# Numbering expert chunks at their first token, inside the routing rounds of pass 4 of a graph network kernel

## The chip, the cores and the metric

One core of a Trainium2 chip runs the whole program. The metric is the device time of one execution, in microseconds; the median of the runs shown is compared.

## What is computed

Four graph layers follow each other on 6250 nodes of 256 features and 106250 edges; each result is added to its input and normalised. The third layer ends in a mixture of experts, and that is the part that matters here:

```python
x = gc + (feats @ W_res + b_res)
logits = x @ Wg + bg                        # 64 experts
vals, idx = jax.lax.top_k(logits, 2)
gates = jax.nn.softmax(vals, axis=-1)
...
rank = jnp.arange(N * TOP_K) - offs[e_s]    # place of the token among its expert's
valid = rank < CAP                          # CAP = 1024
...
h1 = jax.nn.gelu(jnp.einsum('ecd,edh->ech', h, w1) + b1[:, None, :], approximate=False)
h2 = jnp.einsum('ech,ehd->ecd', h1, w2) + b2[:, None, :]
...
return jnp.zeros((N, D), x.dtype).at[tok_s].add(g_s[:, None] * y_s)
```

## The kernel before

The nodes lie in 49 tiles of 128 rows. Six passes run over the edges (pass 0 the first layer, 1 to 3 the second, 4 the third, 5 the last). A pass adds up, for each target tile, the rows of its source nodes. Sparse tiles get theirs by indirect DMAs (POOL, L2308), each 128 rows, and products with one-hot pick matrices (VectorE L2981, TensorE L2381); 22 dense tiles are products with stored blocks (L2405), spread over the first 150 of pass 4's 162 gather steps. Every engine walks through the same list of steps, and at step g it does, in the order of the tiles, what EVENTS names for g. In pass 4 a tile whose sum ends at step e has: at e+1 its operand (Z, VectorE, L3252), e+2 transposes (T, TensorE), e+3 the layer's products (L, L2523), e+4 the finish (F, VectorE, L3269, writes the row tile HN), e+5 the gate transposes (GT, L2532), whose copy is ScalarE's, e+6 the gate's products (G, L2550, with ranks behind them), e+7 the routing (LG, VectorE, route). Tiles end mostly three steps apart, so one step holds the routing of a tile, the finish of the next and the operand of the one after it, in this order.

A routing round picks the best two of 64 logits for each token of a tile and writes two one-hot rows per token (OHS). Ranks have to follow the order of the tokens, and the tiles don't end in order; RANKED says how many tiles are ranked before each of the 50 rounds. For a ranked tile TensorE multiplies the one-hots with a triangle and adds the counts of the tiles before it (L2540 to L2542); VectorE multiplies the result with each one-hot (ranked, L3323) and sums it (positions, L3314 to L3317) to a rank, and its low seven bits, the lane.

After pass 4 the counts of the experts become numbers of chunks of 128 tokens and, by a triangle product, the offset of each expert's first chunk (L3432 to L3445); each token looks its offset up (L3450, L3453), which gives its chunk. To list the rows of each chunk, each of the 98 pairs (tile, choice) has two lane one-hots that carry the row's number in a low and a high part (lane_one_hots, L3359 and L3360, made from step 150 on, as many as are known) and a chunk one-hot (L3468, 24 buffers); TensorE adds their products up (L2606, L2607). From the sums comes the index tile IDXC (L3470, L3471). POOL gathers 120 chunks of expert inputs by it (L2324), SP loads the weights of the chunks' experts (L2225 to L2229) as it reads the expert numbers ET, and TensorE multiplies them (L2618 to L2637). Before that SP loads the first biases behind s_route, and it waits for s_inv once, behind the weights of chunk 0, to load the edge bins.

Of the kernel before, what the change touches and what calls it, by code (L numbers as in the profile page):

```python
# [6 lines left out]
D = 256  # L7
P = 128
# [20 lines left out]
NE = 64  # L29
# [1412 lines left out]
OHN = 24  # L1442
PAIRS = 6
# [14 lines left out]
def gnn(nc, a, out):  # L1458
# [4 lines left out]
    with ctx:  # L1463
# [71 lines left out]
        ET = TZT[:, 0:MC].bitcast(i32)  # L1535
        nchb, trii, onesl, real = TM1[:, 0:P], TM1[:, P:2 * P], TZ[:, 0:P], tri[:, LAST:LAST + 1]
# [74 lines left out]
        s_rk = sem("rank_products_done")  # L1611
# [146 lines left out]
        LT, TOP, OFFB = scratch(NE), scratch(NE), scratch(NE // 2, bf16)  # L1758
        RMUL = scratch(3 * 2 * NE)
        OHLO, OHHI = (HH[:, n * NT * P:(n + 1) * NT * P].bitcast(bf16) for n in range(2))  # L1760
        OHC5 = pick[:, 512:512 + OHN * P // 2].bitcast(bf16)
        LOOK = [Hb[:, n * GW // 2:(n + 1) * GW // 2].bitcast(bf16) for n in range(2)]
# [165 lines left out]

        def lanes_at(g):

            free = range(DSTEPS, STEPS[4])
            made = 0
            for step in free:
                known = 2 * max([RANKED[p + 1] for p in range(NT) if SEQ[4][p][0] + OFFSETS[4]["LG"] < step] + [0])
                more_made = min(made + PAIRS, known)
                if step == g:
                    return range(made, more_made)
                made = more_made
            return range(made, 2 * NT) if g >= STEPS[4] else range(0)
# [104 lines left out]
        def _(sp):  # L2044
# [162 lines left out]
            sp.wait_ge(s_route, 3)  # L2207
# [68 lines left out]
        def _(pool):  # L2276
# [49 lines left out]
            pool.wait_ge(s_route, 4)  # L2326
# [23 lines left out]
        def _(pe):  # L2350
# [161 lines left out]
            def layer(k, q):  # L2512
# [7 lines left out]
                if n:  # L2520
                    pe.wait_ge(s_u, n)
                for i, (v, m, b) in enumerate(pairs):
                    last = mm(bank(layer_bank(k), D), v, wmat(m, b), start=i == 0, stop=i == len(pairs) - 1)  # L2523
                last.then_inc(s_mm, 1)

            def gate_transposes(p):
# [4 lines left out]
                for b in range(2):  # L2531
                    last = nc.tensor.transpose(bank(3, P, b * P), HN[:, o + b * P:o + (b + 1) * P], ident[:, :])  # L2532
                last.then_inc(s_gate, 1)

            def ranks(p):
# [3 lines left out]
                for i, t in enumerate(range(RANKED[p], RANKED[p + 1])):  # L2539
                    mm(bank(7, NE, NE * (i + 1)), trib[:, :], one_hot_of(0, t), start=True, stop=False)  # L2540
                    mm(bank(7, NE, NE * (i + 1)), trib[:, :], one_hot_of(1, t), start=False, stop=False)
                    last = mm(bank(7, NE, NE * (i + 1)), onesb[:, :], earlier(t), start=False, stop=True)  # L2542
                return last

            def gate(p):
# [6 lines left out]
                last.then_inc(s_lg, 1)  # L2552

# [41 lines left out]
            pe.wait_ge(s_route, 1)  # L2595
            mm(bank(7, 1)[0:NE, :], CNT[:, 0:NE], ones[:, 0:1], start=True, stop=True).then_inc(s_rk, 1)

            pe.wait_ge(s_route, 2)
            mm(bank(7, NE, 64), nchb[0:NE, :], tri[0:NE, 0:NE], start=True, stop=True)
            mm(bank(7, 1, 192)[0:NE, :], trii[0:NE, 0:NE], col[0:NE, 1:2], start=True, stop=True).then_inc(s_rk, 1)  # L2600
            pe.wait_ge(s_gap, 2)
            mm(bank(7, MC, 256)[0:1, :], ones[0:NE, 0:1], pick[0:NE, 0:MC], start=True, stop=True).then_inc(s_rk, 1)
            for n in range(2 * NT):
                pe.wait_ge(s_ohc, n + 1)
                c = OHC5[:, n % OHN * P:(n % OHN + 1) * P]
                mm(bank(0, P), OHLO[:, n * P:(n + 1) * P], c, start=n == 0, stop=n == 2 * NT - 1, skip_group_check=True)  # L2606
                mm(bank(1, P), OHHI[:, n * P:(n + 1) * P], c, start=n == 0, stop=n == 2 * NT - 1, skip_group_check=True).then_inc(s_inv, 1)  # L2607
# [83 lines left out]
        def _(act):  # L2691
# [245 lines left out]
        def _(dve):  # L2937
# [237 lines left out]
            def background(k, g):  # L3175
# [26 lines left out]
                if k == 4:  # L3202
                    if g == DSTEPS:
# [392 lines left out]
```

## Time and profile before

| what | value |
|---|---|
| median of 3 runs | 5506.02 us (5499.32 to 5506.60) |
| profiled execution, its own time | 5507.88 us |
| its span | 5506.1 us |
| TensorE busy, matmuls | 4942.4 us, 90% |
| VectorE busy | 3844.2 us, 70% |
| POOL busy | 3530.8 us, 64% |
| TensorE's granted clock, mean | 0.951 |

The busy times are sums over the six passes and the experts, which have different limits; a busy TensorE is not a TensorE at its peak. Times in the rows are counted from the start of the span.

### The profile page before, as it was taken

Reading aid. Unit: us, or ns where it says so; the run is one execution under the profiler, and the core shown is the slowest. Engines: PE = TensorE matmul, PEld = TensorE weight load, DVE = VectorE, ACT = ScalarE, POOL = GpSimd, SP = SyncE. Lnnn points to the kernel's source line nnn. Section 1 sums busy time; section 2 is a strip of 40 time slices with the busy share of each in tenths; the row PEclk is TensorE's granted clock in tenths of the full one; section 3 lists DMA queues with packets and bytes.
Section 4 is the critical chain, followed back from the end, with each engine's and each line's share of the span. In section 5 each row is a group of like instructions: output and inputs, shape, how many; then the busy total and the mean of one; then the engine's idle time right before and its main releaser. Section 6 shows DMA issues by size and latency. Waiting matters only on the chain. (4 is left out here: it accounts for less than half of the span.)

```text
span 5506.1 us, 106122 instructions
## 1 busy us (share of the span) xinstructions
PE 4942.4 (90%) x36731; PEld 4211.8 (76%) x36731; DVE 3844.2 (70%) x14012; ACT 1701.0 (31%) x4819; POOL 3530.8 (64%) x3579
## 2 busy tenths in 40 slices
PE   5989897699998999969999799996899967999997
PEld 3878775488886888858888688885788844787775
DVE  6888889288786888848888444447788746555554
ACT  3888886211111111112222100000333312333332
POOL 6666667577775766656777666663434353777776
PEclk9999998799998999989999899997999967999998
DMA  6444444788888888897777877773999953444443
GB/s 167 146 144 142 143 155 155 221 239 241 240 243 263 234 235 235 237 294 217 231 233 229 270 208 207 208 205 110 286 315 317 306 163 96 112 113 114 112 114 99
DMA packets 668660, 1101.18 MB, mean 200 GB/s; under 512 B 120122, under 2 KB 488888, under 8 KB 665020
## 3 DMA queue, kind: packets, MB, share of 16 engines
q0 software_dynamic: 202304, 595.06, 38.0%
q1 hardware_dynamic: 465818, 499.26, 28.2%
q8 instruction: 300, 4.92, 0.4%
q14 instruction: 238, 1.95, 0.1%
HBM read 964.50 MB, written 130.71 MB: 199 GB/s over the span
## 5 line engine op out<-in xcount | busy, mean ns | idle before, releaser
L2308 POOL DMA_INDIRECT ring<-planes,REC x1458 | 1398.7, 959 | 694.7 <-issue 425.1
L2405 PE MATMUL PS<-HH,more 128*128 128x256 bf16 (+1 forms) x6468 | 787.7, 274 | 43.1 <-DMA more<-dense_blocks 43.1
L2405 PEld LDWEIGHTS PS<-HH,more 128*128 128x128 bf16 x6468 | 631.4, 98 | 136.4 <-DMA more<-dense_blocks 43.9
L2384 PE MATMUL PS<-ring,pick 128*128 128x256 f32 x2106 | 582.3, 406 | 118.6 <-DMA ring<-table,REC 50.2
L2308 POOL DMA_INDIRECT ring<-in_x,REC x555 | 535.5, 965 | 237.1 <-issue 150.3
L2308 POOL DMA_INDIRECT ring<-table,REC x498 | 476.9, 958 | 229.3 <-issue 222.0
L2405 PE MATMUL PS<-HH,pick 128*128 128x256 bf16 (+1 forms) x4851 | 594.9, 274 | 15.1 <-DMA pick<-dense_blocks 15.1
L2381 PE MATMUL PS<-ring,pick 128*128 128x256 bf16 (+1 forms) x4374 | 572.8, 275 | 20.4 <-DMA ring<-planes,REC 18.4
L2308 POOL DMA_INDIRECT more<-planes,REC x486 | 465.0, 957 | 185.8 <-issue 125.7
L2384 PEld LDWEIGHTS PS<-ring,pick 128*128 128x128 f32 x2106 | 396.0, 199 | 235.8 <-DMA ring<-table,REC 75.0
L2405 PEld LDWEIGHTS PS<-HH,pick 128*128 128x128 bf16 x4851 | 473.3, 98 | 85.1 <-DMA pick<-dense_blocks 15.3
L2728 ACT ACTIVATE TZT<-PS 128x256 f32<-128x256 f32 (+1 forms) x294 | 133.4, 454 | 1194.6 <-PE PS L2499 1192.4
L2381 PEld LDWEIGHTS PS<-ring,pick 128*128 128x128 bf16 x4374 | 425.9, 98 | 91.2 <-DMA ring<-planes,REC 24.7
L2324 POOL DMA_INDIRECT ring<-second_outputs,ring x120 | 221.0, 1842 | 390.5 <-PE PS L2618 307.7
L2467 PE MATMUL PS<-HH 128*128 128x256 f32 x1960 | 468.3, 381 | 0.0
L2467 PEld LDWEIGHTS PS<-HH 128*128 128x128 f32 x1960 | 371.8, 191 | 50.7
L2427 PE MATMUL PS<-HH 128*128 128x256 f32 (+3 forms) x1550 | 353.2, 343 | 35.5 <-ACT HH L2775 12.4
L2981 DVE TENSOR_SCALAR pick<-ring,REC 128x128 bf16<-128x128 bf16 x1458 | 286.5, 275 | 132.1 <-PE PS L2381 129.2
L2806 ACT ACTIVATE HH<-iota,HH 128x128 bf16<-128x128 f32 (+1 forms) x884 | 302.1, 391 | 240.3 <-PE PS L2427 228.6
L2979 DVE TENSOR_SCALAR pick<-iota,REC 128x128 f32<-128x128 f32 x1053 | 305.9, 359 | 63.3 <-PE PS L2384 35.0
L3102 DVE TENSOR_SCALAR HH<-HH 128x256 f32<-128x256 f32 x312 | 122.1, 433 | 275.2 <-PE PS L2427 269.8
L2427 PEld LDWEIGHTS PS<-HH 128*128 128x128 f32 (+1 forms) x1550 | 233.8, 159 | 90.7 <-issue 28.0
(379 smaller groups left out, 9686.1 us busy)
## 6 DMA issues: line engine op xcount, KB each, us to landing
HH<-in_L_gnn_w SPq DMA_DIRECT2D x240, 512.0 KB, 5.8
more<-dense_blocks SPq DMA_DIRECT2D x440, 128.0 KB
pick<-dense_blocks SPq DMA_DIRECT2D x330, 128.0 KB
HH<-planes SPq DMA_DIRECT2D x64, 576.0 KB, 7.5
dense_blocks<-HH SPq DMA_DIRECT2D x22, 1568.0 KB, 6.2
planes<-pick SPq DMA_DIRECT2D x147, 192.0 KB
ring<-planes,REC POOLq DMA_INDIRECT x1458
table<-HN SPq DMA_DIRECT2D x147, 128.0 KB
```

The lines of the kernel that those rows point to most:

```text
L2308: pool.indirect_dma_start(slot_row(k, slot, 0, RP if dense else D), None, planes[k] if dense else tables[k], bass.IndirectOffsetOnAxis(ap= ...
L2324: pool.indirect_dma_start(XSB[c % MB], None, x2_dram, bass.IndirectOffsetOnAxis(ap=IDXC[:, c:c + 1], axis=0)).then_inc(s_xl[c % MB], 16)
L2381: last = mm(bank(j % 2, w), slot_pick(k, slot), slot_row(k, slot, PLANE_AT[m], w), start=c == 0 and m == 0, stop=c == WT - 1 and m == 2, s ...
L2384: last = mm(bank(j % 2, D), slot_pick(k, slot), slot_row(k, slot, 0, D), start=c == 0, stop=c == WT - 1)
L2405: last = mm(bank(5 + n % 2, w), block, plane(m, t, w), start=t == 0 and m == 0, stop=t == NT - 1 and m == 2, skip_group_check=True)
L2427: last = mm(bank(b, w, j * 2 * P), sources[slot][:, j * P:(j + 1) * P], targets[slot][:, j * 2 * P:j * 2 * P + w], start=True, stop=not ow ...
L2467: last = mm(bank(sums_bank(v), D), AW32[f % OWN][:, s % 4 * P:(s % 4 + 1) * P], tile(X, s), start=pos == 0 and s == sources[0], stop=pos = ...
L2728: fn(TZT[:, 0:w], bank(2, w), ACT.Copy).then_inc(s_zt, 1)
L2806: last = fn(to[:, j * P:(j + 1) * P], iota[:, :], ACT.Square, bias=lanes[:, 1, 2 * m + j:2 * m + j + 1], scale=-1.0)
L2979: last = v.tensor_scalar(p, iota[:, :], lo, we, ALU.is_equal, ALU.mult)
L2981: last = v.tensor_scalar(p, iotab, lo, None, ALU.is_equal)
L3102: last = v.tensor_scalar(WXD[fw % OWN][:, j * 2 * P:(j + 1) * 2 * P], iota1, BINS5[(u - ND) % 2][:, 0, c], BINS5[(u - ND) % 2][:, 3, c], A ...
```

## The change

Chunks get their numbers in the order in which they begin instead of expert by expert. Each routing round of pass 4 keeps, for every expert, how many ranks its open chunks hold (BOUND), the number of the open one (OPEN) and the last number given (LASTC); TensorE also makes the counts behind the tile (one more product in ranks), and where a count passes BOUND a new chunk begins and gets the next number. ranked grows from 2 to 15 instructions per tile, positions from 4 to 8 per round. positions then builds, at once, the three one-hots of each pair, in six buffers of 128 columns (LISTED) instead of whole arrays, and list_rows, called behind the gate of the next round, adds three products per pair to bank 3: low part, high part, and FIRST, which carries the expert's number for lane 0 of a chunk. The sums and look-ups behind pass 4 (two triangle products, offsets, LOOK) and the lane one-hots of the last steps go; ET comes out of the third product, so SP now waits for the end of the listing. The gate transposes move from bank 3 to the second half of bank 4, and the layer waits for their copy.

```diff
-OHN = 24
-PAIRS = 6
+LISTED = 6
...
+        FIRST = scratch(NT, bf16)
+        LASTC = scratch(1)
+        CMUL = HS[:, 0:3 * 2 * NE]
+        FRESH, OPEN = (HS[:, (6 + j) * NE:(7 + j) * NE] for j in range(2))
+        BEGUN, UPTO, STEP, CHOSEN = (TR[:, j * NE:(j + 1) * NE] for j in range(4))
+        BOUND = TU[:, 6 * NE:7 * NE]
+        LISTS = pick[:, SLOTS * P // 2:SLOTS * P // 2 + LISTED * P].bitcast(bf16)
+        OHLO, OHHI = ([LISTS[:, (2 * j + m) * P:(2 * j + m + 1) * P] for j in range(LISTED)] for m in range(2))
+        OHC5 = [TU[:, j * P // 2:(j + 1) * P // 2].bitcast(bf16) for j in range(LISTED)]
...
-        def lanes_at(g):
-
-            free = range(DSTEPS, STEPS[4])
-            made = 0
-            for step in free:
-                known = 2 * max([RANKED[p + 1] for p in range(NT) if SEQ[4][p][0] + OFFSETS[4]["LG"] < step] + [0])
-                more_made = min(made + PAIRS, known)
-                if step == g:
-                    return range(made, more_made)
-                made = more_made
-            return range(made, 2 * NT) if g >= STEPS[4] else range(0)
...
-            sp.wait_ge(s_route, 3)
+            sp.wait_ge(s_route, 1)
             sp.dma_start(B1R, a["L2_gnn_b1"]).then_inc(s_b1, 16)
...
+                if k == 4 and q:
+                    pe.wait_ge(s_gatec, q)
...
-                    last = nc.tensor.transpose(bank(3, P, b * P), HN[:, o + b * P:o + (b + 1) * P], ident[:, :])
+                    last = nc.tensor.transpose(bank(4, P, D + b * P), HN[:, o + b * P:o + (b + 1) * P], ident[:, :])
...
-                    last = mm(bank(7, NE, NE * (i + 1)), onesb[:, :], earlier(t), start=False, stop=True)
+                    mm(bank(7, NE, NE * (i + 1)), onesb[:, :], earlier(t), start=False, stop=True)
+                    last = mm(bank(7, NE, NE * (i + 4)), onesb[:, :], earlier(t + 1), start=True, stop=True)
                 return last
+
+            def list_rows(p):
+                for n in range(2 * RANKED[p], 2 * RANKED[p + 1]):
+                    if n == 0:
+                        for j in range(6):
+                            mm(bank(3, NE, j * NE), trib[:, :], earlier(0), start=True, stop=True)
+                    pe.wait_ge(s_ohc, n + 1)
+                    last = dict(start=False, stop=n == 2 * NT - 1, skip_group_check=True)
+                    mm(bank(3, P), OHLO[n % LISTED], OHC5[n % LISTED], **last)
+                    mm(bank(3, P, P), OHHI[n % LISTED], OHC5[n % LISTED], **last)
+                    mm(bank(3, P, D)[0:1, :], FIRST[:, n:n + 1], OHC5[n % LISTED], **last).then_inc(s_inv, 1)
...
+                if p:
+                    list_rows(p - 1)
...
-            pe.wait_ge(s_route, 1)
-            mm(bank(7, 1)[0:NE, :], CNT[:, 0:NE], ones[:, 0:1], start=True, stop=True).then_inc(s_rk, 1)
-
-            pe.wait_ge(s_route, 2)
-            mm(bank(7, NE, 64), nchb[0:NE, :], tri[0:NE, 0:NE], start=True, stop=True)
-            mm(bank(7, 1, 192)[0:NE, :], trii[0:NE, 0:NE], col[0:NE, 1:2], start=True, stop=True).then_inc(s_rk, 1)
-            pe.wait_ge(s_gap, 2)
-            mm(bank(7, MC, 256)[0:1, :], ones[0:NE, 0:1], pick[0:NE, 0:MC], start=True, stop=True).then_inc(s_rk, 1)
-            for n in range(2 * NT):
-                pe.wait_ge(s_ohc, n + 1)
-                c = OHC5[:, n % OHN * P:(n % OHN + 1) * P]
-                mm(bank(0, P), OHLO[:, n * P:(n + 1) * P], c, start=n == 0, stop=n == 2 * NT - 1, skip_group_check=True)
-                mm(bank(1, P), OHHI[:, n * P:(n + 1) * P], c, start=n == 0, stop=n == 2 * NT - 1, skip_group_check=True).then_inc(s_inv, 1)
+                list_rows(p - 1)
+            list_rows(ROUNDS - 1)
...
-                    if g == DSTEPS:
-                        dve.wait_ge(s_dq, QN * ND * 4)
-                    lane_one_hots(lanes_at(g))
...
-                V.link(v.tensor_reduce(RANK[:, c], RMUL[:, 0:n * NE].rearrange("p (n e) -> p n e", e=NE), AX.X, ALU.add))
+                by_expert = lambda b: b[:, 0:n * NE].rearrange("p (n e) -> p n e", e=NE)
+                v.tensor_reduce(CHUNK[:, c], by_expert(CMUL), AX.X, ALU.add)
+                V.link(v.tensor_reduce(RANK[:, c], by_expert(RMUL), AX.X, ALU.add))
+                v.tensor_scalar(CHUNK[:, c], CHUNK[:, c], -1.0, None, ALU.add)
                 V.link(v.tensor_scalar(RANKI[:, c], RANK[:, c], 0.0, None, ALU.add))
+                v.tensor_scalar(SELC[:, c], SEL[:, c], float(NE), None, ALU.add)
                 V.link(v.tensor_scalar(LANEI[:, c], RANKI[:, c], P - 1, None, ALU.bitwise_and))
-                v.tensor_copy(LANE5[:, c], LANEI[:, c])
+                V.link(v.tensor_copy(LANE5[:, c], LANEI[:, c]))
+                V.link(v.scalar_tensor_tensor(FIRST[:, c], LANE5[:, c], 0.0, SELC[:, c], ALU.is_equal, ALU.mult))
+                if lo == 0:
+                    for j in range(2):
+                        dve.wait_ge(s_pl[j], planes_stored(j, 4 * NT))
+                for i in range(2 * lo, 2 * hi):
+                    if i >= LISTED:
+                        dve.wait_ge(s_inv, i - LISTED + 1)
+                    lane = LANE5[:, i:i + 1]
+                    v.tensor_scalar(OHLO[i % LISTED], iotab, lane, lanei[:, :], ALU.is_equal, ALU.mult)
+                    v.tensor_scalar(OHHI[i % LISTED], iotab, lane, float(i // 2), ALU.is_equal, ALU.mult)
+                    v.tensor_scalar(OHC5[i % LISTED], iotab, CHUNK[:, i:i + 1], None, ALU.is_equal).then_inc(s_ohc, 1)
 
             def ranked(p):
                 last = None
                 for i, t in enumerate(range(RANKED[p], RANKED[p + 1])):
+                    rank, count = bank(7, NE, NE * (i + 1)), bank(7, NE, NE * (i + 4))
+                    v.tensor_tensor(FRESH, rank, BOUND, ALU.is_ge)
+                    V.link(v.scalar_tensor_tensor(BEGUN, count, float(CAP), BOUND, ALU.min, ALU.is_gt))
+                    V.link(v.tensor_tensor_scan(UPTO, BEGUN, BEGUN, 0.0, ALU.add, ALU.max))
+                    v.scalar_tensor_tensor(BOUND, BEGUN, float(P), BOUND, ALU.mult, ALU.add)
+                    V.link(v.scalar_tensor_tensor(STEP, UPTO, LASTC, OPEN, ALU.add, ALU.subtract))
+                    v.tensor_tensor(LASTC, LASTC, UPTO[:, NE - 1:NE], ALU.add)
+                    v.tensor_tensor(BEGUN, BEGUN, STEP, ALU.mult)
+                    V.link(v.tensor_tensor(CHOSEN, FRESH, STEP, ALU.mult))
+                    V.link(v.scalar_tensor_tensor(CHOSEN, CHOSEN, 1.0, OPEN, ALU.add, ALU.add))
+                    v.tensor_tensor(OPEN, OPEN, BEGUN, ALU.add)
+                    V.link(v.scalar_tensor_tensor(CHOSEN, rank, float(CAP), CHOSEN, ALU.is_lt, ALU.mult))
                     for s in range(2):
-                        last = v.tensor_tensor(RMUL[:, (2 * i + s) * NE:(2 * i + s + 1) * NE], one_hot_of(s, t), bank(7, NE, NE * (i + 1)), ALU.mult)
+                        v.tensor_tensor(RMUL[:, (2 * i + s) * NE:(2 * i + s + 1) * NE], one_hot_of(s, t), rank, ALU.mult)
+                        last = v.tensor_tensor(CMUL[:, (2 * i + s) * NE:(2 * i + s + 1) * NE], one_hot_of(s, t), CHOSEN, ALU.mult)
+                    V.link(last)
...
-            v.tensor_tensor(trii, tri[:, :], ident[:, :], ALU.add)
             v.tensor_copy(onesl, real.broadcast_to((P, P)))
-            v.tensor_copy(CNT[:, 0:NE], earlier(NT)).then_inc(s_route, 1)
-            dve.wait_ge(s_rk, 1)
-            V.link(v.tensor_scalar(coli[0:NE, 0:1], bank(7, 1)[0:NE, :], float(CAP), float(P - 1), ALU.min, ALU.add))
-            V.link(v.tensor_scalar(coli[0:NE, 1:2], coli[0:NE, 0:1], 7, None, ALU.arith_shift_right))
-            V.link(v.tensor_copy(col[0:NE, 1:2], coli[0:NE, 1:2]))
-            v.tensor_scalar(nchb[0:NE, :], ones[0:NE, :], col[0:NE, 1:2], None, ALU.mult).then_inc(s_route, 1)
-            v.tensor_scalar(OKAY, RANK, float(CAP), None, ALU.is_lt)
-            V.link(v.tensor_scalar(RANKI, RANKI, 7, None, ALU.arith_shift_right))
-            v.tensor_scalar(OKAY[:, 2 * NT - 2:], OKAY[:, 2 * NT - 2:], real, None, ALU.mult)
-            dve.wait_ge(s_rk, 2)
-            V.link(v.tensor_copy(col[0:NE, 2:3], bank(7, 1, 192)[0:NE, :]))
-            v.tensor_copy(OFFB, bank(7, NE, 64))
-            v.tensor_scalar(pick[0:NE, 0:P], iota[0:NE, :], col[0:NE, 2:3], None, ALU.is_ge)
-            v.tensor_scalar(pick[0:NE, P:MC], iota[0:NE, 0:MC - P], float(P), col[0:NE, 2:3], ALU.add, ALU.is_ge).then_inc(s_gap, 1)
-            dve.wait_ge(s_gap, 2)
             pairs = lambda b: b.rearrange("p (t s) -> p t s", s=2)
-            g3 = lambda b: b.rearrange("p (t e) -> p t e", e=NE)
-            for s in range(2):
-                last = v.tensor_tensor(g3(LOOK[s]), g3(OHS[s]), OFFB.unsqueeze(1).broadcast_to((P, NT, NE)), ALU.mult)
-            V.link(last)
-            for s in range(2):
-                last = v.tensor_reduce(pairs(SELC)[:, :, s], g3(LOOK[s]), AX.X, ALU.add)
-            V.link(last)
-            V.link(v.tensor_tensor(SELC, SELC, RANKI, ALU.add))
-            V.link(v.scalar_tensor_tensor(CHUNK, SELC, 1.0, OKAY, ALU.add, ALU.mult))
-            V.link(v.tensor_scalar(CHUNK, CHUNK, -1.0, None, ALU.add))
-            dve.wait_ge(s_rk, 3)
-            V.link(v.tensor_scalar(ET[0:1, :], bank(7, MC, 256)[0:1, :], float(NE - 1), None, ALU.min))
-            V.link(v.tensor_scalar(col[0:1, 5:6], bank(7, 1, 256 + MCR)[0:1, :], float(NE), None, ALU.not_equal))
+            v.tensor_scalar(OKAY, CHUNK, 0.0, None, ALU.is_ge)
+            V.link(v.tensor_scalar(col[0:1, 5:6], LASTC[0:1, :], float(MCR), None, ALU.is_ge))
             V.link(v.tensor_tensor(col[0:1, 6:7], col[0:1, 6:7], col[0:1, 5:6], ALU.add))
             v.tensor_scalar(FLAG[0:1, :], col[0:1, 6:7], 1.0, None, ALU.min).then_inc(s_flag, 1)
-            v.scalar_tensor_tensor(SELC, SELC, float(P), LANE5, ALU.mult, ALU.add).then_inc(s_route, 1)
-            lane_one_hots(lanes_at(STEPS[4]))
-            for n in range(2 * NT):
-                if n >= OHN:
-                    dve.wait_ge(s_inv, n - OHN + 1)
-                v.tensor_scalar(OHC5[:, n % OHN * P:(n % OHN + 1) * P], iotab, CHUNK[:, n:n + 1], None, ALU.is_equal).then_inc(s_ohc, 1)
             dve.wait_ge(s_inv, 2 * NT)
-            V.link(v.tensor_copy(SQ[:, 0:P], bank(0, P)))
-            v.scalar_tensor_tensor(IDXC, bank(1, P), float(P), SQ[:, 0:P], ALU.mult, ALU.add).then_inc(s_idx, 1)
+            V.link(v.tensor_copy(SQ[:, 0:P], bank(3, P)))
+            v.scalar_tensor_tensor(IDXC, bank(3, P, P), float(P), SQ[:, 0:P], ALU.mult, ALU.add).then_inc(s_idx, 1)
+            v.tensor_scalar(ET[0:1, :], bank(3, P, D)[0:1, :], float(NE - 1), None, ALU.min)
+            v.scalar_tensor_tensor(SELC, CHUNK, float(P), LANE5, ALU.mult, ALU.add).then_inc(s_route, 1)
```

## Rows read from the trace of the kernel before

**Rows 1.** Busy time by stretch: length, PE, PEld, DVE, ACT, POOL, granted clock, DMA share, GB/s

```profile
3300.00:3400.00 100.00, 100.00 (x875) 88.92 (x873) 44.21 (x209) 6.90 (x15) 68.63 (x73) 1.00 0.72 208
...
3770.00:3790.00 20.00, 10.13 (x54) 8.39 (x55) 18.72 (x93) 1.36 (x3) 14.81 (x16) 0.68 0.58 165
...
3900.00:3950.00 50.00, 47.95 (x475) 43.50 (x471) 42.62 (x107) 16.76 (x55) 22.70 (x11) 1.00 1.01 329
```

**Rows 2.** Waits from 3200 to 3760 us: total, times, longest

```profile
DVE HH L3323 <- PE PS L2542: 97.1, 25, 3.9
...
DVE HH L3340 <- PE PS L2550: 62.6, 17, 3.8
```

**Rows 3.** Timeline of VectorE in a round that ranks two tiles: start, length

```profile
3215.08 0.61 DVE L3323 TENSOR_TENSOR HH<-HH,PS 128x64 f32<-128x64 bf16 x4 [3.93 <-PE PS L2542]
3215.61 0.21 DVE L3340 TENSOR_TENSOR HH<-PS,BG 128x64 f32<-128x64 f32 x1
3215.86 0.42 DVE L3314 TENSOR_REDUCE HH<-HH 128x4 f32<-128x256 f32 x1
...
3216.80 0.21 DVE L3327 TENSOR_REDUCE HH<-HH 128x1 f32<-128x64 f32 x1
3217.05 0.29 DVE L3328 SCALAR_TENSOR_TENSOR HH<-HH,IM 128x64 f32<-128x64 f32 x1
...
3219.47 0.42 DVE L3269 TENSOR_TENSOR HN<-PS,VEC 128x256 f32<-128x256 f32 x1
```

**Rows 4.** Timeline of TensorE in that same round

```profile
3223.26 0.38 PE L2532 MATMUL PS<-ident,HN 128*128 128x128 f32 x2
...
3223.92 2.46 PE L2405 MATMUL PS<-HH,more 128*128 128x256 bf16 x21
3226.22 1.15 PE L2381 MATMUL PS<-more 128*128 128x256 bf16 x9
```

**Rows 5.** Groups by line and shape on VectorE: busy, mean ns, idle before

```profile
L3023 DVE TENSOR_TENSOR_SCAN HH<-HH,PS 128x931 f32<-128x931 f32 x49 | 102.6, 2093 | 1.7
...
L3468 DVE TENSOR_SCALAR pick<-ring,HH 128x128 bf16<-128x128 bf16 x98 | 16.0, 236 | 0.0
...
L3122 DVE TENSOR_TENSOR_SCAN REC<-REC 128x26 f32<-128x26 f32 x37 | 7.8, 212 | 1.3
```

**Rows 6.** Timeline of TensorE behind two long waits

```profile
2442.50 4.20 PE L2405 MATMUL PS<-HH,more 128*128 128x256 bf16 x21 [13.05 <-DMA more<-dense_blocks]
...
3788.74 0.69 PE L2532 MATMUL PS<-ident,HN 128*128 128x128 f32 x2 [4.87 <-DVE HN L3269]
...
3790.07 2.13 PE L2381 MATMUL PS<-ring,pick 128*128 128x256 bf16 x9
...
3792.86 0.24 PE L2542 MATMUL PS<-HH,onesb 128*128 128x64 bf16 x1
```

**Rows 7.** Timeline of VectorE at the end of pass 4 (routing and finish)

```profile
3783.78 0.34 DVE L3323 TENSOR_TENSOR HH<-HH,PS 128x64 f32<-128x64 bf16 x2
...
3788.26 0.42 DVE L3269 TENSOR_TENSOR HN<-PS,VEC 128x256 f32<-128x256 f32 x1
...
3797.39 0.34 DVE L3323 TENSOR_TENSOR HH<-HH,PS 128x64 f32<-128x64 bf16 x2
...
3809.11 0.34 DVE L3323 TENSOR_TENSOR HH<-HH,PS 128x64 f32<-128x64 bf16 x2
...
3823.74 0.35 DVE L3323 TENSOR_TENSOR HH<-HH,PS 128x64 f32<-128x64 bf16 x2 [0.98 <-PE PS L2542]
...
3829.22 0.34 DVE L3323 TENSOR_TENSOR HH<-HH,PS 128x64 f32<-128x64 bf16 x2
```

**Rows 8.** Timeline between pass 4 and the experts: SP and POOL

```profile
3847.96 0.40 SPq L2225 DMA_DIRECT2D HH<-in_L_gnn_w  x1
...
3864.03 0.39 SPq L2225 DMA_DIRECT2D HH<-in_L_gnn_w  x1
...
3864.85 0.94 POOL L2324 DMA_INDIRECT ring<-second_outputs,ring  x1 [74.50 <-DVE ring L3471]
```

More of the change, by code:

```diff
@@ L1534, in gnn @@
         G12 = sb("G12", 2 * NT)
-        ET = TZT[:, 0:MC].bitcast(i32)
-        nchb, trii, onesl, real = TM1[:, 0:P], TM1[:, P:2 * P], TZ[:, 0:P], tri[:, LAST:LAST + 1]
+        ET = TZT[:, 0:P].bitcast(i32)
+        onesl, real = TZ[:, 0:P], tri[:, LAST:LAST + 1]
         s_const = sem("constants_made")
@@ L1610, in gnn @@
         s_route = sem("route_steps_made")
-        s_rk = sem("rank_products_done")
         s_pr = sem("tiles_routed")
@@ L1757, in gnn @@
         RANKI, LANEI = (scratch(2 * NT, i32) for _ in range(2))
-        LT, TOP, OFFB = scratch(NE), scratch(NE), scratch(NE // 2, bf16)
+        LT, TOP = scratch(NE), scratch(NE)
         RMUL = scratch(3 * 2 * NE)
-        OHLO, OHHI = (HH[:, n * NT * P:(n + 1) * NT * P].bitcast(bf16) for n in range(2))
-        OHC5 = pick[:, 512:512 + OHN * P // 2].bitcast(bf16)
-        LOOK = [Hb[:, n * GW // 2:(n + 1) * GW // 2].bitcast(bf16) for n in range(2)]
+        FIRST = scratch(NT, bf16)
[7 more added lines that the diff above has]
+        OHC5 = [TU[:, j * P // 2:(j + 1) * P // 2].bitcast(bf16) for j in range(LISTED)]
         W1B = [Hb[:, j * 2048:j * 2048 + 1024] for j in range(MB)]
@@ L2325, in _ @@
                                         bass.IndirectOffsetOnAxis(ap=IDXC[:, c:c + 1], axis=0)).then_inc(s_xl[c % MB], 16)
-            pool.wait_ge(s_route, 4)
+            pool.wait_ge(s_route, 2)
             for j in range(MB):
@@ L2757, in gate_copy @@
                     act.wait_ge(s_lg, p)
-                fn(TM1[:, :], bank(3, D), ACT.Copy).then_inc(s_gatec, 1)
+                fn(TM1[:, :], bank(4, D, D), ACT.Copy).then_inc(s_gatec, 1)
             def block_copies(u, n):
@@ L3337, in route @@
                     dve.wait_ge(s_const, 3)
+                    v.memset(BOUND, 0.0)
+                    v.memset(OPEN, 0.0)
+                    v.memset(LASTC, -1.0)
                     V.link(v.memset(earlier(0), 0.0))
@@ L3354, in route @@
                 v.memset(TOP[:, 0:1], 0.0).then_inc(s_pr, 1)
-            def lane_one_hots(found):
-                for n in found:
-                    lane, c = LANE5[:, n:n + 1], slice(n * P, (n + 1) * P)
-                    v.tensor_scalar(OHLO[:, c], iotab, lane, lanei[:, :], ALU.is_equal, ALU.mult)
-                    v.tensor_scalar(OHHI[:, c], iotab, lane, float(n // 2), ALU.is_equal, ALU.mult)
             def one_pass(k):
@@ L3425, in _ @@
                 dve.wait_ge(s_lg, p + 1)
-                ranked(p).then_inc(s_lgc, 1)
+                ranked(p)
+                v.memset(TOP[:, 0:1], 0.0).then_inc(s_lgc, 1)
                 dve.wait_ge(s_lgc, p + 1)
@@ L3475, in _ @@
             V.link(v.tensor_tensor(G12[:, NT:2 * NT], G12[:, 0:NT], RT[:, 0:NT], ALU.mult))
-            dve.wait_ge(s_route, 3)
+            dve.wait_ge(s_route, 1)
             for s in range(2):
```

## Prediction

> **What bounds the kernel now.** I read the page first (span, engines, the 40 slices), then stretches of pass 4 and of what follows, then the waits of pass 4, then two timelines instruction by instruction. The page's chain of waits is no help: it runs through pass 5, which the change leaves alone. The stretches show three regimes. From about 3200 to 3760 us TensorE is busy 100% of the time at full clock and VectorE some 44% [rows 1]: pass 4 is TensorE's, and any idle time of TensorE there is lost for good. From 3760 to 3830 it turns round: the dense blocks are over, VectorE builds lane one-hots and is full, TensorE waits and its granted clock falls [rows 1]. Then comes a serial tail, 35.6 us from the last ranking step on VectorE (3829.22) to the first expert gather on POOL (3864.85) [rows 7, 8].
>
> The second thing to see is the loop that ties VectorE to TensorE in pass 4. In the waits VectorE idles ahead of almost every routing step, 97.1 + 62.6 us in 42 waits, always for TensorE's gate products [rows 2]. Once released it runs routing of tile q-2, the finish of tile q-1 (L3269) and the operand of tile q (L3252), in that order. TensorE needs the finish for the gate transposes (L2532). In a round that ranks two tiles the routing starts at 3215.08 and the finish ends at 3219.47 + 0.42 = 3219.89 [rows 3]; TensorE comes to the transposes at 3223.26 [rows 4]. So VectorE has **3.3 us of slack** in a round of some 12.9 us. It is half idle on average, but only 3.3 us may be added ahead of the finish.
>
> RANKED gives the rounds: of 50, 18 rank two tiles, 13 rank one, 19 none. Up to the end of the dense blocks there are 18 doubles and 6 singles (tiles 0 to 41); the last 7 singles belong to the end.
>
> **Part 1: chunk numbers at the first token (ranked).** Two multiplications per tile become fifteen instructions and one more product on TensorE. Seven are linked (the next waits for their end), eight are not. Unlinked ones of 64 columns start 0.13 us apart (four take 3215.08 to 3215.61); a linked two-tensor instruction costs 0.25 us (3215.61 to 3215.86), a linked scalar_tensor_tensor 0.32 with a pointer scalar (3217.05, 0.29 and the gap) [rows 3]; I take 0.29 for the four here, three of which have a constant. A scan is 212 ns at 26 columns and 2093 at 931 [rows 5], so 2.08 ns a column and 0.29 at 64, 0.33 linked. Sum per tile: 8 x 0.13 + 4 x 0.29 + 0.33 + 2 x 0.25 = 3.03 us. A double adds 6.06 - 0.53 = 5.5, a single 3.03 - 0.26 = 2.8.
>
> The Trainium skill, "VectorE: DVE Perf Modes", section "The DRAIN you can't avoid", says that leaving semaphores out between Vector instructions saves nothing, only their number counts. The rows differ: 0.13 unlinked, 0.25 linked [rows 3]. By that rule all fifteen would cost some 0.27, 4.05 a tile, and the whole sum would come to 5691.
>
> **Part 2: positions and one-hots in the round.** Now positions of a double takes 3215.86 to 3216.80, 0.94 us [rows 3]. It gains an unlinked reduction (0.42 long [rows 3], 0.34 to the next start), two small unlinked instructions (0.17), a link (0.13) and a linked FIRST (0.21): 0.85. Then three one-hots of 128 columns for each of four pairs; 98 such in a row take 16.0 us [rows 5], 0.16 each; the one with two scalars I put at 0.22, an estimate with 0.16 as its lower end. That is 0.54 a pair, 2.2 for four. A double adds 3.05, a single 0.7 + 1.1 = 1.8.
>
> **Sum per round.** A double puts 8.5 us ahead of the finish, against 3.3 of slack: TensorE stands 5.2 us at L2532, 18 times: **+94**. Behind L2532 in TensorE's queue are the next transposes, 21 dense products, nine sparse ones, the gate; nothing may overtake, and POOL, with its ring full, stops too. A single adds 4.6 against 2.7 to 3.1 (3.3 less one tile's update of the counts): 1.5 to 1.9, less the 0.33 that Part 4 gives back: 1.3, 6 times: **+8**. A round that ranks nothing has no stall and wins nothing back, since TensorE has no idle time to give.
>
> **Part 3: the clock.** After a wait of 4.87 us the two L2532 take 0.69 instead of 0.38 and nine sparse products 2.13 instead of 1.15 [rows 4, 6]; the granted clock from 3770 to 3790 is 0.68 of full [rows 1], so TensorE spends part of that stretch at the lower of its two levels, 1.2 GHz. At half speed half of the 4.1 us from 3788.74 to 3792.86 is loss, 2.0, and with the layer behind it I reckon up to 2.8; after a 13.05 us wait 21 dense products take 4.20 instead of 2.46, 1.7 more [rows 4, 6]. The new stalls are about as long as the first of these. 18 x 2.2 = **+40**, between 0 (if 5.2 us doesn't lower it) and 18 x 2.8 = 50.
>
> **Part 4: TensorE's own new work.** Three products of 128 columns a pair; 256 columns cost 0.11 (21 in 3223.92 to 3226.22 [rows 4]), so 0.055 each, an upper bound for the third, whose stationary side is one column. 84 pairs in the full stretch: 13.9, and 42 more count products 1.4: **+15**. The wait for one-hots (s_ohc) adds nothing: they come ahead of the finish, which TensorE has already waited for. Nor does VectorE's wait for a free buffer (s_inv, six pairs back): those products went out at the gate of the round behind the last double. The layer's new wait for the gate copy stands behind a gate that waits for the same.
>
> **Part 5: the end.** The 196 lane one-hots vanish from 3761 to 3829, but the new work takes their place. With routing 4.48 (3783.78 to 3788.26) + 4.6, then 4.85 from the finish to the end of the gate's last product (3792.86 + 0.24), a round is 13.9 us; now it is 13.6 [rows 6, 7]. Over three such rounds that is nearly nothing; the two after them carry fewer lane one-hots and grow by 0.9 and 3.3 (the same terms against 11.7 and 14.6 us now), the last (3823.74 to 3829.22) by 4.6: **+9**. The tail shrinks from 35.6 to 7.4 us: ranked 3.03, handshake 0.2, positions and one-hots 2.6, flags and indices 1.6. **-28**. Of this some is given back: the expert weights of chunk 0 were issued at 3847.96, ahead of the indices, and those of chunk 1 at 3864.03, 0.8 ahead of the gather [rows 8]. Now SP waits for s_route, behind the indices, then issues biases, reads the expert numbers, issues chunk 0 (1.6 + 1.7 us as now) and the bins: chunk 1 comes 4.3 us behind the gather. The expert stretch has its DMA engines full (1.01) beside TensorE's 48 of 50 us [rows 1], so 5.1 us of late start, up to 8.4 with the extra megabyte, mostly stay: **+7**. The end: -12.
>
> **Sum.** 94 + 8 + 40 + 15 - 12 = +145 on the profiled execution's own 5507.9 us; the median of the runs is 1.9 lower: **5651 us**, 2.6% slower.
>
> **Rivals.**
> *The clock holds.* Stalls as above, but 5.2 us isn't enough to lower the clock. For it: the stall is near the shortest wait that I saw lower the clock, and a double's addition may be a little smaller; against: 4.87 us sufficed [rows 6]. 5651 - 40 = 5611.
> *The new chain doesn't overlap.* The four L3323 are independent of each other; the new unlinked ones mostly feed a neighbour, and POOL writes while they run. If all go at a linked spacing of 0.27 (4.05 a tile), a double adds 2 us more: 18 x 2.0 + 4 = 40, 5691. The rows seen so far speak against it [rows 3]. The Trainium skill's rule named in Part 1 asks for it.
> *Faster.* The whole addition hides in VectorE's idle half. A double adds 42 instructions (50 for 8); they fit 3.3 us if they come at 0.079 us each or less, against 0.13 for 64 columns and 0.16 for 128 [rows 3, 5]. Then no stall and no fall of the clock; only Parts 4 and 5 count, and the rounds of the end, rid of their lane one-hots, shrink from 13.6 to some 11.0 (4.48 + 1.7 + 4.85), 8 us over three, instead of growing by 9: 5506 + 15 - 28 + 7 - 8 = 5492. Above 0.08 us an instruction it is decided the other way.
>
> **Chances.** As forecast 0.62; clock holds 0.13; no overlap 0.14; all hidden 0.04; something else 0.07 (0.03 of it slower). The case forecast has its own bounds: 1.2 us either way on a double's addition (22 us), clock 30 to 50, the end -20 to 0: 5615 to 5690. To hold 8 in 10 the range takes in the clock rival on one side and most of the no-overlap rival on the other: 5590 to 5705. What a measurement of this kernel tells from no change is 0.2%, 11 us. Faster by more: the hidden case, 0.04. Within: 0.04, the half-hidden ones among the rest. Slower: 0.92.
>
> **What would show it.** In the changed profile: from 3200 us on TensorE's busy share falls from 100% to some 85%, with waits at the gate transposes for the finish (L3269's counterpart) of about 5 us, every second round, 18 of them; just behind each the granted clock falls in the windows. Pass 4 up to the last ranking step grows by some 165 us. VectorE's routing in a double lasts 13 us instead of 5. Between the last ranking step and the first expert gather 7 to 8 us instead of 35.6. I am wrong if TensorE stays at 100% in pass 4, if the waits fall on another instruction (the listing products for one-hots), or if a double's routing takes under 8.5 us.

## The result and the profile after

The changed kernel takes 5655.55 us (median of 8 runs, 5647.89 to 5663.96) against 5505.95 us before: a ratio of 1.0273, 95% interval 1.0262 to 1.0284. The forecast was 5651 us. The profiled execution is the fastest seen, 5645.58 us, 10 below the median and 137.7 more than the profiled one of before. Line numbers below are those of the changed kernel: the gate transposes are L2526, the finish L3263, the routing begins at L3332 (ranked), the listing products are L2547 to L2549.

Two stretches of pass 4, in the columns of [rows 1]:

```profile
3300.00:3400.00 100.00, 84.93 (x701) 71.86 (x699) 58.64 (x292) 5.29 (x11) 51.19 (x54) 0.96 0.54 153
...
3500.00:3600.00 100.00, 84.91 (x693) 72.00 (x692) 57.31 (x286) 5.89 (x12) 49.42 (x53) 0.91 0.54 155
```

Before, TensorE was busy for 100 us of 100 [rows 1]; now it is busy for 85, and its granted clock falls from 1.00 to 0.91-0.96. VectorE, which got the work, is busy 58%, not 44%: it is far from full, and yet TensorE waits. The waits of TensorE from 3200 to 3905 us (total, times, longest) name the place, and there is only one:

```profile
PE PS L2526 <- DVE HN L3263: 93.1, 20, 5.8
```

VectorE in the round that [rows 3] show, which ranks two tiles:

```profile
3215.81 0.22 DVE L3332 TENSOR_TENSOR HS<-PS,TU 128x64 f32<-128x64 f32 x1 [3.17 <-PE PS L2537]
...
3218.75 0.22 DVE L3332 TENSOR_TENSOR HS<-PS,TU 128x64 f32<-128x64 f32 x1
...
3221.69 0.23 DVE L3366 TENSOR_TENSOR HH<-PS,BG 128x64 f32<-128x64 f32 x1
3221.95 0.42 DVE L3309 TENSOR_REDUCE HH<-HS 128x4 f32<-128x256 f32 x1
...
3225.97 0.20 DVE L3350 TENSOR_REDUCE HH<-HH 128x1 f32<-128x64 f32 x1
...
3228.67 0.42 DVE L3263 TENSOR_TENSOR HN<-PS,VEC 128x256 f32<-128x256 f32 x1
```

From the first ranking step to the finish it now takes 12.86 us (3215.81 to 3228.67) instead of 4.39: 8.47 more. Each tile's chunk arithmetic takes 2.94 (3215.81 to 3218.75), positions and one-hots 4.02 (3221.95 to 3225.97) instead of 0.94.

TensorE behind the stall of the next such round, and the granted clock around it (columns as above):

```profile
3262.80 0.69 PE L2526 MATMUL PS<-ident,HN 128*128 128x128 f32 x2 [4.93 <-DVE HN L3263]
...
3264.13 2.42 PE L2397 MATMUL PS<-HH,ring 128*128 128x256 bf16 x12
...
3268.76 0.22 PE L2547 MATMUL PS<-TU,pick 128*128 128x128 bf16 x1
3268.82 0.22 PE L2548 MATMUL PS<-TU,pick 128*128 128x128 bf16 x1
3268.97 0.22 PE L2549 MATMUL PS<-TU,HH 128*1 128x128 bf16 x1
3269.12 0.23 PE L2547 MATMUL PS<-TU,pick 128*128 128x128 bf16 x1
...
3270.21 1.99 PE L2517 MATMUL PS<-WA,TZT 128*128 128x256 f32 x8
```

```profile
3245.00:3263.00 18.00, 13.07 (x117) 11.37 (x115) 12.88 (x66) 0.98 (x2) 11.70 (x13) 0.99 0.62 177
3263.00:3268.00 5.00, 5.00 (x33) 4.06 (x33) 1.60 (x10) 0.98 (x2) 0.00 (x0) 0.69 0.48 132
3268.00:3279.00 11.00, 11.00 (x93) 9.24 (x92) 5.36 (x25) 0.00 (x0) 5.46 (x6) 1.00 0.47 137
```

Three things are to be seen. The two transposes take 0.69 as in [rows 6], not 0.38 as in [rows 4]. Over the 5 us from 3263 the granted clock is 0.69, so part of them lies at the lower of its two levels, 1.2 GHz. And four listed pairs occupy TensorE for 1.45 us (3268.76 to 3270.21), 0.36 each: from L2547 to L2548 it is 0.06 from start to start, but 0.15 into L2549, whose stationary side is one column, and 0.15 out of it.

The end, in the place of [rows 7, 8]: last ranking step, the index tile, first gather, weights of chunks 0 and 1, first expert product.

```profile
3998.80 0.23 DVE L3332 TENSOR_TENSOR HS<-PS,TU 128x64 f32<-128x64 f32 x1 [0.56 <-PE PS L2537]
...
4005.53 0.29 DVE L3459 SCALAR_TENSOR_TENSOR ring<-PS,VEC 128x128 uint32<-128x128 f32 x1
...
4006.60 0.94 POOL L2316 DMA_INDIRECT ring<-second_outputs,ring  x1 [50.09 <-DVE ring L3459]
...
4007.76 0.40 SPq L2217 DMA_DIRECT2D HH<-in_L_gnn_w  x1
...
4010.29 0.39 SPq L2217 DMA_DIRECT2D HH<-in_L_gnn_w  x1
...
4015.69 3.75 PE L2625 MATMUL PS<-ring,HH 128*128 128x128 f32 x16 [0.96 <-DMA more<-in_L_gnn_b]
```

The tail is 7.8 us (3998.80 to 4006.60) instead of 35.6.

For the balance I use one yardstick throughout: the stretch from the first to the forty-fourth pair of gate transposes (before 3162.32 to 3751.82, 589.50 us; after 3161.05 to 3913.38, 752.33 us), which ends behind the last round with two tiles. It grows by 162.8. Its two ends, before and after:

```profile
3162.32 0.38 PE L2532 MATMUL PS<-ident,HN 128*128 128x128 f32 x2
...
3751.82 0.38 PE L2532 MATMUL PS<-ident,HN 128*128 128x128 f32 x2
```

```profile
3161.05 0.38 PE L2526 MATMUL PS<-ident,HN 128*128 128x128 f32 x2
...
3913.38 0.38 PE L2526 MATMUL PS<-ident,HN 128*128 128x128 f32 x2
```

From there to the first gather it is 113.0 before and 93.2 after, 19.8 less; the rest of the program is 4.0 shorter, and pass 4 began 1.3 earlier: 162.8 - 19.8 - 4.0 - 1.3 = 137.7.

### The profile page after: what moved, and what is told of

Read it like the earlier page. It is cut to its first block and busy times, and to the rows that moved or that the text cites. A ratio compares the mean times of both kernels' runs of the same rounds, so it can differ in the third digit from the quotient of the medians.

```text
span 5643.8 us, 107187 instructions
## 1 busy us (share of the span) xinstructions
PE 5004.1 (89%) x36876; PEld 4239.2 (75%) x36876; DVE 3969.1 (70%) x14758; ACT 1703.0 (30%) x4819; POOL 3538.8 (63%) x3579
## 5 line engine op out<-in xcount | busy, mean ns | idle before, releaser
L2397 PE MATMUL PS<-HH,more 128*128 128x256 bf16 (+1 forms) x6468 | 799.1, 276 | 39.6 <-DMA more<-dense_blocks 39.6
```

Source lines behind the costliest of these rows:

```text
L2397: last = mm(bank(5 + n % 2, w), block, plane(m, t, w), start=t == 0 and m == 0, stop=t == NT - 1 and m == 2, skip_group_check=True)
```

## The experiments

All but two start from the changed kernel. Each ratio is to the kernel before, run on the same chip beside it.

**The same tile shape for the third product.**

```diff
-mm(bank(3, P, D)[0:1, :], FIRST[:, n:n + 1], OHC5[n % LISTED], **last).then_inc(s_inv, 1)
+mm(bank(3, P, D), FIRST[:, n:n + 1].broadcast_to((P, P)), OHC5[n % LISTED], **last).then_inc(s_inv, 1)
```

> Edit: in the listing, the third product's stationary side is the FIRST column repeated over 128 columns instead of the one column, so that all three products have the same tile shape; nothing else changes. Theory (a change of tile shape costs TensorE): four pairs now take 1.44 us (3903.52 to 3904.96), 0.36 a pair; with one shape a pair takes 3 x 0.055 = 0.165, so 82 pairs in rounds without a stall give back 16 us and the 98 pairs up to 19: about 5638 us. Rival (each product costs about 0.12 whatever its shape, its weight load included): no change, 5655 us.

Measured: 5658.15 us (ratio 1.0270, 1.0253 to 1.0287): no change. But locally the theory was right. Four pairs, and the dense products behind the stall ahead of them:

```profile
3267.03 0.69 PE L2526 MATMUL PS<-ident,HN 128*128 128x128 f32 x2 [4.93 <-DVE HN L3263]
...
3268.37 2.76 PE L2397 MATMUL PS<-HH,ring 128*128 128x256 bf16 x12
...
3273.62 0.22 PE L2547 MATMUL PS<-TU,pick 128*128 128x128 bf16 x1
3273.68 0.22 PE L2548 MATMUL PS<-TU,pick 128*128 128x128 bf16 x1
3273.74 0.22 PE L2549 MATMUL PS<-TU,HH 128*128 128x128 bf16 x1
...
3274.29 1.95 PE L2517 MATMUL PS<-WA,TZT 128*128 128x256 f32 x8
```

They take 0.67 us (3273.62 to 3274.29), not 1.45, so the change of tile shape is what doubled them (the edit also widens the product's output from one row to 128). The yardstick only fell to 748.8, 3.6 us where some 16 were expected: TensorE spent more time at the lower clock, as the granted clock from 3300 to 3400 us shows, 0.90 instead of 0.96:

```profile
3300.00:3400.00 100.00, 86.99 (x708) 74.52 (x708) 57.60 (x288) 5.89 (x12) 49.46 (x53) 0.90 0.54 153
```

Over 3200 to 3700 us the five windows of the two kernels average 0.942 and 0.914; 0.028 of 500 us is 14 us, about what the faster products had freed. It did not come out alike behind every stall. From a stalled pair of gate transposes to the next pair, its wait left out, the round is shorter by 0.43 and 0.20 us behind the first two stalls, by -0.10 to 0.18 behind the next eleven, by 1.76, 0.91 and 0.47 behind the three after them and by 0.21 and -0.01 behind the last two. Meanwhile the spacing of the stalls creeps up to the same value in both kernels: 33.98, 34.06, 34.07, 34.09 us before this edit (from the stall at 3262.80 on), 33.78, 33.95, 34.03, 34.09 with it. So the loss is no fixed price of a stall; why the clock takes the gain back in most rounds no run shows. Whether the products' gain counts where nothing stalls is taken up below.

**Products in place of the wait.**

```diff
+if p and RANKED[p] - RANKED[p - 1] > 1:
+    for i in range(80):
+        mm(bank(3, P, 3 * P), trib[:, :], onesb[:, :], start=True, stop=True)
 pe.wait_ge(s_u, nth(4, p) + 1)
```

> Edit: in the 18 rounds that rank two tiles TensorE computes 80 products of 128 columns into an unused corner of bank 3 (about 4.4 us) ahead of its wait for the finish, where it idles 5.0 us now; the results are not used. Theory (the idle stretch lowers TensorE's clock, and what follows pays for it): the gate transposes' wait shrinks to some 0.6 us, VectorE's finish comes no earlier, but the pair of gate transposes goes back from 0.69 to 0.38 us and the 21 dense products behind them from 3.2-3.7 to 2.47; 18 x 2.0 = 36 us less, about 5619 us. Rival (the products behind the wait are slow for another reason, for example VectorE's and ScalarE's traffic at that point): no change, 5655 us, or some us more.

Measured: 5638.79 us (1.0236, 1.0219 to 1.0253). The yardstick fell from 752.3 to 722.6, 29.7 us. The products with a start flag disturbed the listing sums beside them, so this run's experts work on other rows and weights, and its expert stage was 18 us longer. So it was repeated without start flags, on a corner that is cleared once:

```diff
-mm(bank(3, P, 3 * P), trib[:, :], onesb[:, :], start=True, stop=True)
+mm(bank(3, P, 3 * P), trib[:, :], onesb[:, :], start=False, stop=False, skip_group_check=True)
...
-for j in range(6):
+for j in range(8):
     mm(bank(3, NE, j * NE), trib[:, :], earlier(0), start=True, stop=True)
```

> Edit, on the changed kernel: as in e2_warm, 80 products of 128 columns into an unused corner of bank 3 ahead of the wait in the 18 rounds, but now added up without a start flag, on a corner cleared once, so that the listing sums beside them stay as they are. Theory (the idle stretch lowers the clock): the stretch from the gate transposes of tile 0 to those of the tile behind the last double falls by the 29.7 us that e2_warm showed (752.3 to 722.6), and, with the expert stage as in the changed kernel, the total by as much: about 5626 us. Rival (what the clock gives back is lost again in the expert stage): 5639 us, as in e2_warm.

Measured: 5623.25 us (1.0211, 1.0196 to 1.0227), yardstick 722.3; the expert stage is within 1 us of the changed kernel's. TensorE in the round that stood above (line numbers are 3 higher here), with a granted clock of 1.00 from 3300 to 3400:

```profile
3263.51 4.63 PE L2523 MATMUL PS<-onesb,trib 128*128 128x128 bf16 x80
3268.62 0.44 PE L2529 MATMUL PS<-ident,HN 128*128 128x128 f32 x2 [0.47 <-DVE HN L3266]
...
3269.50 1.48 PE L2397 MATMUL PS<-HH,ring 128*128 128x256 bf16 x12
```

The finish comes no earlier (18.1 us from the pair of transposes ahead to the pair behind the wait, in both kernels), and TensorE does useless work, yet the kernel is 32 us faster: the twelve products behind take 1.48 instead of 2.42. The idle stretch itself costs, beyond its length. That price is 30 us over 18 rounds, 1.67 each.

**Positions and one-hots behind the finish.** positions(p) is called behind the picks of the next step:

```diff
-positions(p)
+waiting.append(p)
...
     picks(k, ahead)
...
+    if waiting:
+        positions(waiting.pop())
...
```

> Edit: the positions and the one-hots of a round move in VectorE's order behind the finish, the operand and the next step's pick matrices; the chunk-number arithmetic stays in front. Theory (TensorE's stalls are what VectorE does ahead of the finish, minus the slack): a round with two tiles takes 0.94 + 3.05 = 3.99 us less ahead of the finish, so the wait at the gate transposes falls from 5.03 to 1.0 us, 18 x 4.0 = 72 us less, and the clock is no longer lowered, 36 us less: about 5547 us; 5583 if the short waits lower the clock too. Rival (VectorE's total work or the wait for listed one-hots sets the pace): the wait turns up at the listing products instead, and the time stays above 5630 us.

Measured: 5540.49 us (1.0055, 1.0038 to 1.0072). The waits at the gate transposes from 3200 to 3800 us:

```profile
PE PS L2526 <- DVE HN L3263: 20.6, 17, 1.7
```

93.1 became 20.6, in the places and near the size that the theory named (1.15 us in most rounds, 1.0 expected). The granted clock is 1.00 from 3200 to 3780 us. The rival is out.

**The routing cut in two.** The best two, the running counts, positions and one-hots go behind the operand:

```diff
-                if RANKED[p + 1] > RANKED[p]:
-                    positions(p)
+            def choose(p):
+                q = tile_at(4, p)
                 V.link(best_of(BEST[:, q:q + 1], SEL[:, 2 * q:2 * q + 1], 0, q))
...
                 v.memset(TOP[:, 0:1], 0.0).then_inc(s_pr, 1)
+                if RANKED[p + 1] > RANKED[p]:
+                    positions(p)
...
+for name, p in events(k, g):
+    if name == "LG":
+        choose(p)
```

> Edit: the routing is cut in two; the chunk-number arithmetic and the logits' sum stay where they are, the choice of the best two, the running counts, the positions and the one-hots move behind the finish and the operand of the same step. Theory (as above): ahead of the finish stand 6.3 us in a round with two tiles against about 8.2 us that TensorE needs, so there is no stall up to the end of the dense blocks: 93 us of stalls and 39 us of clock gone, about 5523 us, slower than the kernel before only by TensorE's new products. Rival (the delay moves to the rank products of the next round, which wait for the choice, or to the listing products): at most half of that, 5590 us or more.

Measured: 5509.48 us (1.0005, 0.9996 to 1.0015), better than expected. From 3200 to 3780 us TensorE has one wait of 0.2 us, and it is full at full clock again:

```profile
3300.00:3400.00 100.00, 100.00 (x875) 87.22 (x872) 68.13 (x343) 5.89 (x12) 65.32 (x69) 1.00 0.68 197
```

The yardstick is 622.5, that is 33.0 above 589.5. With no stall and no fall of the clock, those 33.0 are TensorE's own new products. From there to the first gather it takes 75.3 us instead of 93.2, since in the last rounds too the finish no longer stands behind the one-hots; this covers the 14 us beyond the expectation.

**Both: the routing cut in two, and the third product over 128 columns.**

> Edit: the routing cut in two (choice, positions and one-hots behind the finish and the operand) together with the third listing product over 128 columns. With the cut alone TensorE has no stall up to the end of the dense blocks and the time was 5509 us; the wide column took four pairs from 1.44 to 0.67 us but not the total, while TensorE still stalled. Theory (the freed time was eaten by more time at the lower clock behind the stalls): without stalls the wide column now gives its 0.19 a pair, 82 pairs, 16 us: about 5493 us, below the kernel before (5507) by 0.25%. Rival (the products' gain is given back elsewhere whatever the clock does): 5509 us, no change against the cut alone.

Measured: 5505.04 us (0.9991, 0.9982 to 1.0000), nearer the rival. The yardstick fell by 7.9 to 614.6, half of what was expected, and the clock is not the reason: it is 1.00 from 3200 to 3780 us. The waits from 3200 to 3780 us, and the listing products of a round:

```profile
PE PS L2547 <- DVE TU L3326: 3.4, 15, 0.3
```

```profile
3285.68 0.22 PE L2547 MATMUL PS<-TU,pick 128*128 128x128 bf16 x1
...
3286.66 0.23 PE L2547 MATMUL PS<-TU,pick 128*128 128x128 bf16 x1 [0.24 <-DVE TU L3326]
...
3286.83 1.95 PE L2517 MATMUL PS<-WA,TZT 128*128 128x256 f32 x8
```

TensorE had caught up with VectorE: the four pairs take 1.15 us (3285.68 to 3286.83), because the one-hots arrive at VectorE's pace.

**The listing one place later.** To both edits comes a third:

```diff
 last.then_inc(s_lg, 1)
-if p:
-    list_rows(p - 1)
...
+for name, p in events(k, g):
+    if name == "G" and p:
+        list_rows(p - 1)
```

> Edit, on the kernel with the routing cut in two and the wide third product: the listing products of the round before are issued behind the layer's products of the same step, not between the gate and the layer. Theory (with the faster products TensorE came to the one-hots before VectorE had made them, 24 waits, 16.8 us, some 9 of them ahead of the end of the dense blocks): those waits go, from the gate transposes of tile 0 to those of tile 41 the stretch falls from 614.6 to about 606 us (589.5 before the change), and the time from 5505 to about 5496 us. Rival (the late release of the six one-hot buffers makes VectorE wait in its place): 5505 us or more.

Measured: 5493.83 us (0.9972, 0.9960 to 0.9984), the yardstick 606.4 (it runs to the transposes that the expectation calls tile 41's):

```profile
3167.62 0.38 PE L2526 MATMUL PS<-ident,HN 128*128 128x128 f32 x2
...
3774.00 0.38 PE L2526 MATMUL PS<-ident,HN 128*128 128x128 f32 x2
```

No wait of TensorE is left from 3200 to 3770 us. Against the cut alone the yardstick is 16.1 us shorter (622.5 to 606.4): without stalls the faster products do give what they promise, so what ate their gain in the first experiment hangs on the stalls. This version is 0.28% faster than the kernel before, 14.2 us, where the change as it was made is 149.6 slower.

**The slack, measured on the kernel before.** N linked multiplications of 64 columns ahead of the rest of the routing, in the 18 rounds with two tiles:

```diff
 ranked(p)
+if RANKED[p + 1] - RANKED[p] > 1:
+    for i in range(N):
+        V.link(v.tensor_tensor(TOP, BG[:, :], BG[:, :], ALU.mult))
```

With N = 12:

> Edit, on the kernel before: in the 18 rounds that rank two tiles VectorE does 12 linked multiplications of 64 columns more (0.25 us each, 3.0 us) behind the ranked tiles and ahead of the rest of the routing, into a scratch row that is overwritten; nothing else changes. Theory (3.3 us of slack ahead of the finish): no stall, 5507 us, the same as before. Rival (any work ahead of the finish delays TensorE, as routing and finish stand on the path): 18 x 3.0 = 54 us more, 5561 us.

Measured: 5509.00 us (1.0001, 0.9992 to 1.0011). 3.0 us more per round cost nothing. With N = 20:

> Edit, on the kernel before: the same with 20 linked multiplications, 5.0 us. Theory (3.3 us of slack, and waits under 2 us leave the clock): a wait of about 1.7 us at the gate transposes in each of the 18 rounds, 31 us more, 5538 us; the gate transposes behind it take about 0.44 us, not 0.69. Rival 1 (VectorE is half idle, 5 us are hidden): 5507 us. Rival 2 (no slack): 18 x 5.0 = 90 us more, 5597 us.

Measured: 5551.71 us (1.0077, 1.0061 to 1.0092), 45 us more where 31 were expected. The waits are the expected ones, 33.4 us in 18. Two of the rounds, and the granted clock behind the second wait:

```profile
3255.17 0.44 PE L2532 MATMUL PS<-ident,HN 128*128 128x128 f32 x2 [1.83 <-DVE HN L3269]
3268.10 0.38 PE L2532 MATMUL PS<-ident,HN 128*128 128x128 f32 x2
...
3310.75 0.44 PE L2532 MATMUL PS<-ident,HN 128*128 128x128 f32 x2 [1.79 <-DVE HN L3269]
...
3311.63 4.12 PE L2405 MATMUL PS<-HH,more 128*128 128x256 bf16 x21
...
3325.35 0.38 PE L2532 MATMUL PS<-ident,HN 128*128 128x128 f32 x2
```

```profile
3311.00:3325.00 14.00, 14.00 (x105) 11.70 (x104) 6.70 (x33) 0.98 (x2) 6.61 (x7) 0.88 0.59 170
```

Behind a wait of 1.83 the next round takes 12.93 us, behind one of 1.79 it takes 14.60, with the granted clock at 0.88. That happened in 2 of the 18 rounds. So the slack is as forecast, and a wait costs a little more than its length: the transposes run at 0.44 instead of 0.38, and now and then the clock falls.

## Why the prediction held, and which of its terms did not

**The slack and the double rounds: right.** 8.47 us were added where 8.5 were worked out (2.94 a tile against 3.03; 3.08 for positions and one-hots against 3.05). The 18 stalls are 91 us against 94, 5.1 each against 5.2. The 12 and 20 extra instructions on the kernel before bracket the 3.3 us, the first deferral shortens most stalls by 3.9 us where 4.0 was taken from ahead of the finish, and the second, which takes more, removes them.

**No overlap in the new chain: out.** Unlinked steps start 0.13 to 0.15 us apart in the changed kernel too, linked ones 0.25 to 0.32. By the prediction's estimate each tile would be 4.05 if nothing overlapped; the trace has 2.94. The rule of the Trainium skill that was weighed there ("VectorE: DVE Perf Modes", section "The DRAIN you can't avoid") was read too widely: that section also says that a next operation that is not held starts earlier. With that the trace agrees, 0.13 to 0.15 unlinked against 0.25 to 0.32 linked.

**The single rounds: 8 forecast, 2.0 found** (waits of 1.51 and 0.48). The working left out that TensorE's new listing products stand between the gate and the layer, so that TensorE comes to the gate transposes later and waits less. The record bears this out: the first single, which has no listing ahead of it, waits the 1.51, and with the faster listing products of the first experiment the other five wait 0.3 to 0.5 us more each, all six together 3.9.

**The clock: 40 forecast, 30 found,** 1.67 a round instead of 2.2. The mechanism is shown by filling the wait; the size was too near the upper end, the case with the layer behind the stall at half speed.

**TensorE's own new work: 15 forecast, 33 found.** This is the step that failed: "Three products of 128 columns a pair; 256 columns cost 0.11 (21 in 3223.92 to 3226.22 [rows 4]), so 0.055 each, an upper bound for the third, whose stationary side is one column". It was no upper bound. The third product has another tile shape (128*1 in the profile), and both changes of shape cost 0.15 us; with one shape, and the listing out of VectorE's way, the same products cost 16.9 (606.4 - 589.5), close to the 15. The Trainium skill, "TensorEngine Tiling (Array Packing)", section "Key Properties", says of a change of the tiling mode: "Mode switching requires drain". The trace would agree if the product with one column runs in another mode, which no run here shows; what the runs show is the price of the shape, 0.15 against 0.055 to 0.06 in the experiment with one shape.

**The end: -12 forecast, -24 found in the profiled execution.** Up to the first gather the forecast was +9 - 28 = -19, and it is -19.8. Of the +9, the 0.9 and 3.3 of two rounds do not follow from the lines that the prediction names (13.9 against 11.7 and 14.6 gives 2.2 and -0.7); the last three rounds grew by 1.3, 2.2 and 4.3. The rest, +7 for later weights, is -4.0 there. The weights are late as described, 1.2 and 3.7 us behind the gather (4007.76 and 4010.29 against 4006.60), and the second chunk's products begin 3.5 us later after the gather than before. Whether it stays lost one execution can't tell: from the first gather to the start of the last products the profiles of before and its two variants have 555.8 to 560.0 us, mean 557.5, and those of the changed kernel and the variants that list the same rows 557.2 to 572.3, mean 564.0. That is 6.5 apart and fits the 7, but the scatter is as large, and the kernels differ; no run took the weights alone. It stays open.

By the yardstick: stalls 93.1, new products 33.0, clock 30.0, together 156.1 of 162.8. The last 6.7 fit a term that the prediction left out, the restart at each wait. In the run with 20 instructions most rounds ahead of a wait are 0.16 us longer than in the kernel before, the wait itself left out, and those behind one 0.23; the changed kernel shows the same (ahead of a wait 13.13 against 12.97 with the routing cut in two; behind one, with the products in place of the wait, 14.43 against 14.20). Over 18 stalls that is 7.0.

So the sum came out within 5 us of the median with terms that missed in opposite directions: the new products by +18 and what was left out by +7, the clock by -10, the single rounds by -6, the stalls by -3 and, in the profiled execution, the end by -12. That the slack, the place and the length of the stalls were right is what the runs support; that the total was so close is luck.

## What to carry to other kernels

An engine that is half idle can still be the bound: what counts is how much can stand ahead of the one instruction that the full engine waits for. Measure that slack, and put new work behind that instruction rather than in front of it; here the same work in another order is worth 146 us. When the stalls are gone, look at the new products' spacing and at who is early for whom, as each repair uncovers the next bound.

## What the runs showed of the hardware

- A product whose stationary side has one column, between products with 128, costs TensorE 0.15 us into and 0.15 out of it, where the same product with the column repeated 128 times costs 0.055 to 0.06 each way.
- Idle time of TensorE is not the whole price of a stall: filling 4.6 of 5.0 us with useless products made the kernel 32 us faster. Waits of 1.7 to 2.3 us lowered the granted clock in 2 of 18 rounds (0.88 behind one of them, a wait of 1.79), waits of 4.1 to 5.8 us did so in all 18 rounds of the changed kernel (1.2 to 2.5 us longer each than the same rounds behind waits of at most 1.7, where the granted clock is 1.00).
- What was freed at TensorE behind stalls mostly came back as time at the lower clock: 0.78 us saved on four pairs, and behind 14 of 18 stalls the round was shorter by at most 0.21 us; the granted clock from 3200 to 3700 us fell from 0.942 to 0.914. Without stalls the gain stayed.
- The expert stage, with its DMA engines full (1.01 in [rows 1]), varies between 556 and 572 us from profile to profile, more than several of the effects looked for.
